# Layers and a gated pass of a graph network that work on pairs of edge chunks instead of single ones

**Trace summary.** One profiled execution on the slowest core, in us unless ns is written; L12 is line 12 of the kernel. 1 busy time (PEld: TensorE's weight loads), 2 busy tenths in 40 slices (PEclk: granted clock), 3 DMA queues, 4 the chain that ended last, 5 costly groups with the idle time before them and its releaser, 6 DMA issues. The chain is left out here.

```text
span 6787.8 us, 117598 instructions
## 1 busy us (share of the span) xinstructions
PE 4611.0 (68%) x23471; PEld 3740.6 (55%) x23472; DVE 3137.2 (46%) x8623; ACT 2987.3 (44%) x9494; POOL 3458.8 (51%) x3947
## 2 busy tenths in 40 slices
PE   3588885666757777847777445557677777567887
PEld 2366664555546665736566345446455555345665
DVE  6455544444434444434444434444325555634445
ACT  0244443544425555435555234443225555345554
POOL 0155555555465555555555656555335555235553
PEclk9999997999988888978888756668787777666666
DMA  5433335333413333323333055554332222633333
GB/s 99 115 110 109 109 102 97 97 96 95 81 48 91 90 90 90 44 79 91 89 91 65 20 162 168 163 163 74 98 124 76 78 77 76 41 90 78 79 77 76
DMA packets 591258, 627.54 MB, mean 92 GB/s; under 512 B 318447, under 2 KB 485253, under 8 KB 591109
## 3 DMA queue, kind: packets, MB, share of 16 engines
q0 software_dynamic: 163840, 423.87, 24.2%
q1 hardware_dynamic: 368164, 190.45, 11.6%
q10 hardware_dynamic: 59104, 11.80, 1.1%
HBM read 481.69 MB, written 143.24 MB: 92 GB/s over the span
## 5 line engine op out<-in xcount | busy, mean ns | idle before, releaser
L845 POOL DMA_INDIRECT G<-h_dram,idx x1872 | 1776.7, 949 | 1303.3 <-issue 418.2
L931 PE MATMUL ps_e<-nnw,attT 128*128 128x256 f32 x2808 | 995.5, 441 | 415.3 <-ACT attT L956 194.6
L938 PEld LDWEIGHTS ps_a<-hotm,msg 128*128 128x128 f32 x5616 | 957.3, 219 | 562.9 <-ACT msg L973 213.3
L938 PE MATMUL ps_a<-hotm,msg 128*128 128x128 f32 x5616 | 996.6, 306 | 377.6 <-DVE arena L1004 275.7
L837 ACT ACTIVATE hotm<-dist,ones 128x128 f32<-128x128 f32 x2292 | 888.0, 388 | 350.5 <-DMA bias<-L_gnn_bias 252.6
L831 ACT ACTIVATE dist<-iota,meta 128x128 f32<-128x128 f32 x2340 | 923.7, 395 | 183.5 <-ACTq L226 111.2
L1004 DVE TENSOR_TENSOR arena<-ps_a,arena 128x256 f32 x1404 | 587.9, 419 | 724.9 <-issue 230.5
L931 PEld LDWEIGHTS ps_e<-nnw,attT 128*128 128x128 f32 x2808 | 494.0, 219 | 493.7 <-ACT attT L956 221.9
L639 POOL DMA_INDIRECT rec_dram<-rec,pos x392 | 383.6, 979 | 624.1 <-ACT rec L515 541.1
L845 POOL DMA_INDIRECT arena<-rel_dram,idx x468 | 450.2, 962 | 449.8 <-DVE msg L1512 250.0
L973 ACT ACTIVATE msg<-prodm 128x256 f32<-128x256 f32 x936 | 380.8, 407 | 670.8 <-DMA h_dram<-rec 194.1
(11 more groups left out here) (274 smaller groups left out, 7839.3 us busy)
## 6 DMA issues: line engine op xcount, KB each, us to landing
gate<-rec_dram SPq DMA_DIRECT2D x156, 384.0 KB
G<-h_dram,idx POOLq DMA_INDIRECT x1872
rel_dram<-stage SPq DMA_DIRECT2D x25, 1040.0 KB
attT<-attT_dram SPq DMA_DIRECT2D x104, 144.0 KB
rec_dram<-empty SPq DMA_DIRECT2D x1, 11242.0 KB, 68.4
at<-edge_attr SPq DMA_DIRECT2D x98, 112.0 KB
rec_dram<-empty SPq DMA_DIRECT2D x75, 146.0 KB, 5.6
h_dram<-hs SPq DMA_DIRECT2D x75, 128.0 KB
```

Source lines behind the costliest of these rows:

```text
L845: pool.indirect_dma_start(G[:, n % width, :], None, table, bass.IndirectOffsetOnAxis(ap=idx[:, which, n:n + 1], axis=0)).then_inc(sem(f"sw ...
L931: t.matmul(ps_e[s % BANKS][:], attT[:, s // HU, s % HU, :], nnw[:], start=True, stop=True).then_inc(sem("ew"), 1)
L938: last = t.matmul(ps_a[s % BANKS][:, h, :], msg[:, s % RING, h * P:(h + 1) * P], hot[:, s, :], start=True, stop=True)
```

**Starting point.**

| what | value |
|---|---|
| time, median of 3 runs | 6779.95 us |
| the profiled execution: time, span | 6789.64 us, 6787.8 us |
| TensorE matmul (PE) busy | 4611.0 us (68%) |
| VectorE (DVE) busy | 3137.2 us (46%) |
| ScalarE (ACT) busy | 2987.3 us (44%) |
| GpSimd (POOL) busy | 3458.8 us (51%) |
| mean granted TensorE clock | 0.804 of full speed |
| gathers of the layers and the gated pass (L845) | 1872 of 949 ns |
| multiplication for the edge weights (L931) | 2808 records |
| aggregation of the layers (L938), of the gated pass (L1156) | 5616 and 1872 records |

**Task.**

```python
def _rgcn_layer(x, src, dst, edge_type, edge_attr, W, root, bias, nn_w, nn_b):
    edge_w = edge_attr @ nn_w.T + nn_b              # 32 -> 256, for every edge
    msg = relu(x[src] * edge_w)
    out = x @ root + bias
    for r in range(3):
        m = where((edge_type == r)[:, None], msg, 0)
        out = out + segment_sum(m, dst) / maximum(count(r, dst), 1)[:, None] @ W[r]
    return out

def _gated(h, src, dst, rbf, ...):
    gate = sigmoid(silu(rbf @ W1 + b1) @ W2 + b2)
    aggr = segment_sum(gate * h[src], dst)
    return h + silu(concatenate([h, aggr], -1) @ U1 + c1) @ U2 + c2

h = relu(layernorm(x))
x = x + three times _rgcn_layer, from h
x = x + _gated(relu(layernorm(x)), ...)
x = x + a relational attention, then x = x + a distance attention
```

**Patch.** All loops walk 9 pairs a turn. A bank holds the results of two chunks (ps_e, ps_a: 2 x 256 float32), so that three banks hold six chunks; TensorE does both chunks of a step and signals once; VectorE's product is one operation over two chunks, and so is ScalarE's ReLU; the additions to the buckets stay single. Products have a ring of three pairs. In the layers the messages lie in the space of X (18 slots), which is loaded again from x, in three parts, in the last layer's second half; in the gated pass the product is written over the gathered rows, and a slot comes free for the next gather after the aggregation rather than after the product. Attribute and gate rows come in three parts of six chunks instead of two of nine and six of three. The one-hot matrices of the gated pass get 18 slots instead of six. VectorE adds seven pairs after the start of a chunk instead of eight chunks (layers) and four (gated pass).

```diff
 RING, BANKS = 6, 3
+PU = U // 2
+PART, PARTS0 = 6, 3
+LATE = 7
 U3, Q3 = 20, 5
...
+        def both(pair):
+            n, i, s = pair
+            return [(n * 2 + j, i, s * 2 + j) for j in range(2)]
+        def gather_rows(pool, chunks, table, which, G, free, pairs=False):
             width = G.shape[1]
             for n in range(*chunks):
-                if n >= width:
+                if n >= width and pairs:
+                    if n % 2 == 0:
+                        pool.wait_ge(sem(free), upto((n - width) // 2))
+                elif n >= width:
                     pool.wait_ge(sem(free), upto(n - width))
                 pool.indirect_dma_start(G[:, n % width, :], None, table, bass.IndirectOffsetOnAxis(
                     ap=idx[:, which, n:n + 1], axis=0)).then_inc(sem(f"sw_g{n % width}"), 16)
...
+                        att = sb(pctx, "att", [P, U, A32]) if l == 0 else None
                         G = sb(pctx, "G", [P, U, D])
-                        prod = sb(pctx, "prodm", [P, 2, D]) if l > 0 else None
-                        msg = sb(pctx, "msg", [P, RING, D])
+                        prod = sb(pctx, "prodm", [P, BANKS, 2, D]) if l > 0 else None
+                        msg = X[:, 0:U, :]
                         hot = sb(pctx, "hotm", [P, U, P])
                         dist = sb(pctx, "dist", [P, 2, P])
-                        ps_t = [ps(pctx, f"ps_t{b}", [A32, P]) for b in range(2)]
-                        ps_e = [ps(pctx, f"ps_e{b}", [P, D]) for b in range(BANKS)]
-                        ps_a = [ps(pctx, f"ps_a{b}", [P, DH, P]) for b in range(BANKS)]
+                        ps_t = ps(pctx, "ps_t", [A32, 2, P])
+                        ps_e = [ps(pctx, f"ps_e{b}", [P, 2, D]) for b in range(BANKS)]
+                        ps_a = [ps(pctx, f"ps_a{b}", [P, 2, DH, P]) for b in range(BANKS)]
...
-                                for c0, c1, c7 in walk(nc.tensor, TURNS1, 0, 1, 7):
+                                for c0, c1, c4 in walk(nc.tensor, TURNS1, 0, 1, 4, width=PU):
...
                                     if c1:
                                         n, i, s = c1
...
                                         pe.wait_ge(sem("prod"), upto(n - BANKS))
-                                        t.matmul(ps_e[s % BANKS][:], attT[:, s // HU, s % HU, :], nnw[:], start=True, stop=True).then_inc(sem("ew"), 1)
-                                    if c7:
-                                        n, i, s = c7
+                                        for j in range(2):
+                                            last = t.matmul(ps_e[s % BANKS][:, j, :], attT[:, s * 2 + j, :], nnw[:], start=True, stop=True)
+                                        last.then_inc(sem("ew"), 1)
+                                    if c4:
+                                        n, i, s = c4
                                         pe.wait_ge(sem("prod" if l == 0 else "msg"), upto(n))
-                                        pe.wait_ge(sem("hot"), upto(n))
-                                        pe.wait_ge(sem("acc"), upto(n - BANKS))
-                                        for h in range(DH):
-                                            last = t.matmul(ps_a[s % BANKS][:, h, :], msg[:, s % RING, h * P:(h + 1) * P], hot[:, s, :],
-                                                            start=True, stop=True)
+                                        pe.wait_ge(sem("hot"), upto(n * 2 + 1))
+                                        pe.wait_ge(sem("acc"), upto((n - BANKS) * 2 + 1))
+                                        for j in range(2):
+                                            for h in range(DH):
+                                                last = t.matmul(ps_a[s % BANKS][:, j, h, :], msg[:, s * 2 + j, h * P:(h + 1) * P], hot[:, s * 2 + j, :],
+                                                                start=True, stop=True)
                                         last.then_inc(sem("agg"), 1)
                             @block.scalar
...
+                                        first, second = both(c0)
+                                        one_hot_distance(act, first, meta[:, ds(first[0]), 0], dist)
+                                        one_hot_distance(act, second, meta[:, ds(second[0]), 0], dist)
+                                        act.wait_ge(sem("agg"), upto(n - PU))
+                                        one_hot_row(act, first, dist, hot[:, first[2], :])
+                                        one_hot_row(act, second, dist, hot[:, second[2], :])
...
-                                        act.wait_ge(sem("agg"), upto(n - RING))
-                                        nc.scalar.activation(msg[:, s % RING, :], prod[:, s % 2, :], ACT.Relu).then_inc(sem("msg"), 1)
+                                        act.wait_ge(sem("agg"), upto(n - PU))
+                                        nc.scalar.activation(msg[:, s * 2:s * 2 + 2, :], prod[:, s % BANKS, :, :], ACT.Relu).then_inc(sem("msg"), 1)
...
-                                    if c2:
-                                        n, i, s = c2
-                                        dve.wait_ge(sem(f"sw_g{s}"), (gathered + i + 1) * 16)
+                                bucket = Buckets(nc, mybir.EngineType.DVE, bmap[0:1, 0, :], KD - 1, LATE * 2, part=HU)
+                                for c1, c7 in walk(nc.vector, TURNS1, 1, LATE, width=PU):
+                                    if c1:
+                                        n, i, s = c1
+                                        for j in range(2):
+                                            dve.wait_ge(sem(f"sw_g{s * 2 + j}"), (gathered + i + 1) * 16)
                                         dve.wait_ge(sem("ew"), upto(n))
+                                        of = G[:, s * 2:s * 2 + 2, :]
                                         if l == 0:
-                                            dve.wait_ge(sem("agg"), upto(n - RING))
-                                            v.scalar_tensor_tensor(msg[:, s % RING, :], ps_e[s % BANKS][:], 0.0, G[:, s, :],
+                                            dve.wait_ge(sem("agg"), upto(n - PU))
+                                            v.scalar_tensor_tensor(msg[:, s * 2:s * 2 + 2, :], ps_e[s % BANKS][:], 0.0, of,
                                                                    ALU.max, ALU.mult).then_inc(sem("prod"), 1)
                                         else:
-                                            dve.wait_ge(sem("msg"), upto(n - 2))
-                                            v.tensor_tensor(prod[:, s % 2, :], G[:, s, :], ps_e[s % BANKS][:], ALU.mult).then_inc(sem("prod"), 1)
-                                    if c8:
-                                        n, i, s = c8
-                                        b = bucket(c8)
-                                        dve.wait_ge(sem("agg"), upto(n))
-                                        dve.wait_ge(sem("acc"), upto(n - 1))
-                                        to = acc0[:, ds(b), :]
-                                        v.tensor_tensor(to, ps_a[s % BANKS][:].rearrange("p h n -> p (h n)").unsqueeze(1), to, ALU.add).then_inc(sem("acc"), 1)
+                                            dve.wait_ge(sem("msg"), upto(n - BANKS))
+                                            v.tensor_tensor(prod[:, s % BANKS, :, :], of, ps_e[s % BANKS][:], ALU.mult).then_inc(sem("prod"), 1)
+                                    if c7:
+                                        dve.wait_ge(sem("agg"), upto(c7[0]))
+                                        for n, i, s in both(c7):
+                                            b = bucket((n, i, s))
+                                            dve.wait_ge(sem("acc"), upto(n - 1))
+                                            to = acc0[:, ds(b), :]
+                                            v.tensor_tensor(to, ps_a[c7[2] % BANKS][:, s % 2].rearrange("p h n -> p (h n)").unsqueeze(1), to,
+                                                            ALU.add).then_inc(sem("acc"), 1)
...
                                     if final:
+                                        if isinstance(i, int) and s == 0:
+                                            for q in range(PARTS0):
+                                                dve.wait_ge(sem(f"x_in{q}"), 16)
                                         dve.wait_ge(sem("added"), done + PER)
                                         v.tensor_tensor(X[:, ds(t), :], X[:, ds(t), :], hn[:, s:s + 1, :], ALU.add).then_inc(sem("x"), 1)
-                            if not final:
-                                @block.sync
-                                def _(sp):
+                            @block.sync
+                            def _(sp):
+                                if final:
+                                    for q in range(PARTS0):
+                                        sp.dma_start(X[:, q * PART:(q + 1) * PART, :],
```

(158 more changed lines are left out.)

3 lines of the change are left out of this document (removed).

**After the run.** The edit cost 12.7% of the run time.

The changed kernel takes 7637.68 us (median of 8 runs) against 6782.28 us: 1.1265 times as long, 95% interval 1.1251 to 1.1279. It is slower by 12.7%; 6470 us, faster, was forecast.

A forecast was written before the change was run, and what follows sets the result against it. It took a chain of stops, with no engine full, to bound the kernel. 6780 us less 239 (layers) and 89 (gated pass), plus 14 (loading x again), gave 6466 us; it predicted 6470 us, range 6250 to 6640.

The forecast's parts named there:

- the new rings: In all chunk loops: two chunks a bank and 18 message slots give six chunks of room, covering stops of 2.5 to 4 us.
- The 1.50 us a chunk forecast for the layers: Chunk loops of the three layers: 1.50 us a chunk after the change, against 1.67 us read in the trace before.
- the term of 239 us less for the three layers: Three layers' chunk loops: 1,404 chunks, each 0.17 us cheaper, together 239 us less.
- A stop of 2.56 us: In a layer: the length of a stop read from the trace before; in the gated pass 4.37 us.
- The slower way that was named: Gated pass: gathers wait longer for slots, 0.2 us a chunk more, nothing won in layers; about 6888 us; slower had chance 0.07.
- the 89 that were expected: Gated pass: 468 chunks, each 0.19 us cheaper at 1.42 us a chunk, together 89 us less.
- The second load of x: Before the last layer's first addition: loading 18 tiles of x again (2.36 MB) adds about 14 us, most of it exposed.

**Why the prediction was wrong.**

**The main cause.** VectorE's addition to the buckets was moved to seven pairs after the start of a chunk, three pairs behind the aggregation that feeds it, and there are just three banks. TensorE's next aggregation then needs an addition that VectorE makes in the same step, after a product that waits for edge weights which TensorE makes in that step too. The two engines take turns: 3.76 us a pair in an undisturbed step, 4.62 us on average in the second layer, against 3.23 us for two chunks before. The three layers' loops grew from 801, 756 and 755 us to 1078, 1082 and 1076. With the layers' lag cut to six pairs and nothing else changed the kernel took 6732.2 us, with five 6655.2 us, against 7637.7 with seven and 6782.3 before; and single chunks, given a lag that ends on the same bank, took 8257.7 us. So it is the lag, not the pairs. That it counts against the number of banks follows from the program and fits all five kernels below; a kernel with more banks was not run.

| kernel | steps by which the needed addition precedes the product that waits for TensorE | second layer's loop, us | time, us |
|---|---|---|---|
| single chunks, before | 3 | 755.5 | 6782.3 |
| pairs, five late | 2 | 728.5 | 6655.2 |
| pairs, six late | 1 | 753.2 | 6732.2 |
| pairs, seven late (the change) | 0 | 1082.0 | 7637.7 |
| single chunks, eleven late in layers two and three | 0 | 1478.5 | 8257.7 |

**The step that failed.** The prediction counted the new rings (six chunks of banks, 18 messages) and took them as room: a stop of 2.5 to 4 us would be covered by six chunks. Room is the ring less the distance at which its last user runs. The change's later addition used up all of it in the layers: TensorE had zero banks to go ahead. It stood idle 1.77 us in each undisturbed step, and 3.24 us where VectorE stopped 1.61 us to read the buckets' numbers. That the addition came later stood in the diff and in the description; it was not traced through the order of the two engines' steps. The 1.50 us a chunk forecast for the layers came out at 1082.0 / 468 = 2.31 in the second, and the term of 239 us less for the three layers at 925.0 us more.

**The second step that failed.** With the circle open (the layers' additions five pairs late) the layers took 764.8, 728.5 and 727.9 us, 90 us less than before together and not 239. The room did not cover the stops. A stop of 2.56 us was read before, without knowing what ended it; with pairs and an open circle such stops lasted about 5 us (the last section shows what ended them).

**The slower way that was named** did not happen: gathers of the gated pass, waiting for slots until after the aggregation, were to cost 0.2 us a chunk there, with nothing won in the layers. The gated pass ran faster, 68 gathers in 100 us instead of 64.

**What was right in direction.** The gated pass did gain: 55.2 us, of the 89 that were expected. Its product waits for no result of TensorE directly, only for slots 18 chunks round, so by the program the same late addition does not close a tight circle there. Which part of the change brings the 55 us was not separated. In the layers, too, the change helps once the circle is open: with five pairs of lag the second layer takes 728.5 us, 27 less than before.

**The second load of x**, into the space that the messages had used, was priced at 14 us, mostly exposed. The first addition that needs it waited 1.06 us for it:

```profile
4639.80 0.42 DVE L1111 TENSOR_TENSOR X<-X,hn 128x256 f32<-128x256 f32 x1 [1.06 <-DMA X<-x]
```

Up to a microsecond before the load landed VectorE was waiting for results of TensorE or working on them, so nearly all of the load was covered. The term was mis-sized by having been put on the path without looking at what ran beside it.

**How a page reads here.** The Trainium skill, "Perfetto Trace Analysis", section "Optimization Strategy", says that the same gap, repeated on the engine that should be saturated, can mean that the next tile finds no room in on-chip memory (buffer count, tile sizes). The gap of 1.77 us ahead of each aggregation is of that look, and it appeared with twice the chunks in the same three banks. The idle time ahead of the aggregation that the addition ended fell from 2052.2 us to 817.2 with one pair less of lag and to 513.6 with two (matmuls and weight loads counted together), with not one buffer more. Who ended the gap (the addition), and what that engine did just before it, decided.

**What to carry to other kernels.**

A ring's room is its slots less the lag between its filler and its emptier, in steps. Before making a consumer later, write for each wait of the producer: which step of the consumer satisfies it, and which result of the producer does that step wait for first? If both are the same step, the engines take turns, though the ring here held twice the bytes; one step less of lag was worth 905.5 us. And before counting on room to cover a stop, find the signal that ends it.

**What the runs showed of the hardware that was not expected.**

A circle of two engines can cost more than its links at full speed. With single chunks and additions eleven chunks after the start instead of eight TensorE waited 0.94 us in each step of 2.98 us, its granted clock was 0.50 (the lower of its two levels, 1.2 GHz) from 2200 to 3480 us and again from 3670 to 5140, and the matmuls of a chunk took 2.26 us instead of 1.21. With pairs it waited 1.77 us in 3.76, a larger part, and the clock in that stretch was 0.84. So the share of waiting alone does not tell which level is granted.

Stops of about 5 us stayed when the circle was open, and they have a rhythm. With five pairs of lag VectorE's products come four at a time, every 12.5 to 12.7 us, though a turn of the loop is about 28 us for nine pairs. The products around two stops, and the windows of 1 us in which the products resumed (columns as in the windows above: busy us and count of PE, PEld, DVE, ACT, POOL; clock; DMA share; GB/s):

```profile
2293.49 0.69 DVE L1018 TENSOR_TENSOR prodm<-G,ps_e 128x512 f32<-128x512 f32 x1 [5.05 <-DMA h_dram<-hn]
2295.00 0.68 DVE L1018 TENSOR_TENSOR prodm<-G,ps_e 128x512 f32<-128x512 f32 x1
2296.81 0.69 DVE L1018 TENSOR_TENSOR prodm<-G,ps_e 128x512 f32<-128x512 f32 x1 [0.23 <-ACT X L992]
2299.04 0.69 DVE L1018 TENSOR_TENSOR prodm<-G,ps_e 128x512 f32<-128x512 f32 x1
2306.19 0.69 DVE L1018 TENSOR_TENSOR prodm<-G,ps_e 128x512 f32<-128x512 f32 x1 [5.56 <-DMA h_dram<-hn]
...
2293.00:2294.00 1.00, 0.00 (x0) 0.00 (x0) 0.51 (x1) 0.00 (x0) 0.00 (x0) 1.00 0.00 0
2306.00:2307.00 1.00, 0.28 (x1) 0.00 (x0) 0.81 (x2) 0.43 (x2) 0.00 (x0) 1.00 0.00 0
```

GpSimd issues eight gathers between two stops, and the DMA engines moved nothing in the two microseconds in which VectorE went on. It looks as if the gathers' signals were late, and the bracket names a DMA, but that name is a guess, and the trace's semaphores show another cause. Ahead of the product at 2293.49 VectorE was past its waits for both gathers by 2289.0 us. What it lacked was TensorE's signal for the edge weights. Their matmuls ended at 2288.37 us by the trace (ends are modelled), and the signal came at 2293.47, 5.1 us later. Those of the next two pairs, whose matmuls ended at 2290.13 and 2291.88, followed within 0.3 us.

The stop of 2.56 us in the kernel before, at 2210.07, was of the same kind: the signals of aggregations that ended from 2205.82 to 2207.58 us came from 2209.94 to 2210.14. In both cases they came after GpSimd had issued a row of gathers, six there and eight here. Whether the gathers hold the signals up, or the matmuls really end later than the trace puts them, no run shows. It fits that pairs won 27 us in the second layer and not the 80 that a third of the forecast 239 would be, but no run took these stops away.
